# Expert outputs stored at their token's place by GpSimd, read back by plain loads

### What is the reference?

```python
x = x + _L0_xattn_ref(ctx_512, _layernorm(x), ...)   # graph attention, 2 rounds
x = x + _L0_ffn_ref(_layernorm(x), ...)              # the sparse mixture
x = x + _L1_xattn_ref(ctx_512, _layernorm(x), ...)   # learned graph from a top-k of similarities
x = x + _L1_ffn_ref(_layernorm(x), ...)              # causal attention, then a 32-expert mixture

def _L0_ffn_ref(hidden_states, w_router, w_gate, w_up, w_down):
    x = hidden_states.reshape(-1, 256)                       # 1024 tokens
    probs = softmax(x @ w_router)
    top_vals, top_idx = top_k(probs, 2)
    out = zeros_like(x)
    for e in range(8):
        w_e = sum(where(top_idx == e, top_vals, 0.0), axis=-1)
        g = x @ w_gate[e] * 0.5
        u = x @ w_up[e]
        h = silu(g) * u @ w_down[e] * 0.25                   # 256 -> 512 -> 256
        out = out + w_e[:, None] * h
    return out
```

### Which lines change?

TensorE's small products carry a third column group, the `kind` of a row (0 empty, 1 the token's first expert, 2 its second), which ScalarE writes into `token`. From it VectorE works out a second index, `put_id`: the place in `y_rows` of that token and kind, or one of 384 spare rows for an empty row. The store in the loop is then an indirect one by GpSimd, and the 16 gathers become 8 plain loads by SyncE, two to each graph. `wo_g` is loaded without a wait for the tokens.

```diff
-        token = sb_sparse("token", [P, K0 * T, 2 * TILES], BF16)
+        token = sb_sparse("token", [P, K0 * T, 3 * TILES], BF16)
...
-        y_rows = nc.dram_tensor("y_rows", (TILES * P, D), F32, kind="Internal").ap()
+        y_rows = nc.dram_tensor("y_rows", (SLOTS + 3 * P, D), F32, kind="Internal").ap()
...
-            def store_rows(j):
-                sp.wait_ge(S["y_copied"], j + 1)
-                sp.dma_start(y_rows[j * P:j * P + P, :], yg[:, j % 3, :]).then_inc(S[f"y_out{j % 3}"], 16)
-
-            for j in range(TILES):
-                store_rows(j)
+            for par in range(3):
+                sp.wait_ge(S[f"y_out{par}"], 16 * len(range(par, TILES, 3)))
+            for b in range(B):
+                for k in range(K0):
+                    rows = y_rows[(k * T + NT * b) * P:(k * T + NT * b + NT) * P, :]
+                    sp.dma_start(ytok[:, k, NT * b:NT * b + NT, :], rows.rearrange("(u p) c -> p u c", p=P)
+                                 ).then_inc(S[f"tok_in{b}"], 16)
...
-            sp.wait_ge(S["tok_in7"], 16 * K0)
             load_output(0)
...
                     if n % T == 0:
                         pe.wait_ge(S["place_done"], n // T + 1)
-                    mm = pe.matmul(bank[2][:, 0:2 * TILES], hot[:, n, :], token[:, n, :],
+                        pe.wait_ge(S["kind_done"], n // T + 1)
+                    mm = pe.matmul(bank[2][:, 0:3 * TILES], hot[:, n, :], token[:, n, :],
                                    start=n == 0, stop=n == K0 * T - 1)
...
             copy_sim_features(1)
+            act.wait_ge(S["hot_done"], 1)
+            for k in range(K0):
+                act.activation(token[:, k * T:k * T + T, 2 * TILES:], tile_hot[:, k * T:k * T + T, :], ACT.Copy,
+                               scale=float(k + 1)).then_inc(S["kind_done"], 1)
...
+            def put_rows(j):
+
+                pool.wait_ge(S["y_copied"], j + 1)
+                pool.indirect_dma_start(
+                    out=y_rows, out_offset=bass.IndirectOffsetOnAxis(ap=put_id[:, j:j + 1], axis=0),
+                    in_=yg[:, j % 3, :], in_offset=None).then_inc(S[f"y_out{j % 3}"], 16)
+
+            pool.wait_ge(S["put_done"], 1)
             for j in range(3, TILES):
                 gather_rows(j)
                 if j - 1 < len(WQK_PARTS):
                     low_weights(0, j - 1)
-            for par in range(3):
-                pool.wait_ge(S[f"y_out{par}"], 16 * len(range(par, TILES, 3)))
-            for t in range(T):
-                for k in range(K0):
-                    pool.indirect_dma_start(
-                        out=ytok[:, k, t, :], out_offset=None, in_=y_rows,
-                        in_offset=bass.IndirectOffsetOnAxis(ap=slot[:, k, t:t + 1], axis=0)).then_inc(S[f"tok_in{t}"], 16)
+                if j >= 5:
+                    put_rows(j - 5)
+            for j in range(TILES - 5, TILES):
+                put_rows(j)
...
-                dve.tensor_copy(slot[:], at_f[:]).then_inc(S["slot_done"], 1)
...
-                chain.link(dve.tensor_copy(low_id[:], bank[2][:, 0:TILES]))
-                dve.scalar_tensor_tensor(row_id[:], bank[2][:, TILES:2 * TILES], float(P), low_id[:], ALU.mult, ALU.add
-                                         ).then_inc(S["idx_done"], 1)
+                chain.link(dve.tensor_copy(ids[:], bank[2][:, 0:3 * TILES].rearrange("p (m j) -> p m j", m=3)))
+                low, high, kind = (ids[:, m, :] for m in range(3))
+                dve.scalar_tensor_tensor(row_id[:], high, float(P), low, ALU.mult, ALU.add).then_inc(S["idx_done"], 1)
+                dve.scalar_tensor_tensor(unused[:], kind, 0.0, before[:, P + TILES + P + 1:], ALU.is_equal, ALU.mult)
+                chain.link(dve.scalar_tensor_tensor(low, high, float(P), low, ALU.mult, ALU.add))
+                chain.link(dve.scalar_tensor_tensor(low, kind, float(T * P), low, ALU.mult, ALU.add))
+                dve.scalar_tensor_tensor(put_id[:], low, -float(T * P), unused[:], ALU.add, ALU.add
+                                         ).then_inc(S["put_done"], 1)
...
-                dve.wait_ge(S[f"tok_in{t}"], 16 * K0)
+                dve.wait_ge(S[f"tok_in{t // NT}"], 16 * K0)
```

More of the change, by code:

```diff
@@ L41 @@
 ROUND = float(2 ** 23)
-SPARE = 122
+SPARE = 186
 F32 = mybir.dt.float32
@@ L222, in build @@
         sb_sparse("ahead", [P, 2 * HC * (REP + 1) * HD])
-        before = sb_sparse("before", [P, P + TILES + P + 1])
+        before = sb_sparse("before", [P, P + TILES + P + 1 + TILES])
         ones = sb_sparse("ones", [P, P])
@@ L228, in build @@
         chosen = marks[:].rearrange("p e t -> p t e")[:, 0:T, :]
-        spread = sb_sparse("spread", [P, 3, T, E0])
+        spread = flat(actT)[:, (K0 * T + E0) * TILES:(K0 * T + E0) * TILES + 3 * T * E0].rearrange(
+            "p (j t e) -> p j t e", j=3, t=T)
         pick = sb_sparse("pick", [P, T, E0])
@@ L237, in build @@
         at_row = sb_sparse("at_row", [P, K0 * T])
-        low_id = sb_sparse("low_id", [P, TILES])
+        ids = sb_sparse("ids", [P, 3, TILES])
         row_id = sb_sparse("row_id", [P, TILES], I32)
+        unused = sb_sparse("unused", [P, TILES])
+        put_id = sb_sparse("put_id", [P, TILES], I32)
         owner = sb_sparse("owner", [P, TILES])
@@ L242, in build @@
         last = sb_sparse("last", [P, 2, T])
-        slot = sb_sparse("slot", [P, K0, T], I32)
         w_tok = sb_sparse("w_tok", [P, K0, T])
@@ L304, in build @@
             "xg_in0", "xg_in1", "xg_in2", "y_out0", "y_out1", "y_out2",
-            *(f"tok_in{t}" for t in range(T)),
+            *(f"tok_in{b}" for b in range(B)),
             "att_in", "wqk_in", "wv_in", "wo_in", "moe_in0", "moe_in1",
@@ L310, in build @@
             "ctx_in", "ind_in", "x_lead", "x_var", "x_base", "x_rms", "ind_done", "zero_done", "wa_done", "row_zeroed",
-            "chosen_done", "earlier_done", "count_ready", "slot_done", "owner_done", "place_done", "idx_ready", "idx_done", "rows_out",
+            "chosen_done", "earlier_done", "count_ready", "owner_done", "hot_done", "kind_done", "put_done", "place_done", "idx_ready", "idx_done", "rows_out",
             "xg_turned", "xgT_copied", "gate_ready", "up_ready", "gact_done", "hid_done",
@@ L1757, in router0 @@
                 dve.scalar_tensor_tensor(at_row[:], at_tile[:], -float(P), flat3(at_f[:]), ALU.mult, ALU.add)
-                chain.link(dve.tensor_tensor(tile_hot, bcast(before[:, P:P + TILES], 1, K0 * T), bcast(at_tile[:], 2, TILES),
-                                             ALU.is_equal))
-                dve.tensor_scalar(token[:, :, 0:TILES], tile_hot, before[:, P + TILES + P:], None, ALU.mult)
+                dve.tensor_tensor(tile_hot, bcast(before[:, P:P + TILES], 1, K0 * T), bcast(at_tile[:], 2, TILES),
+                                  ALU.is_equal).then_inc(S["hot_done"], 1)
+                dve.wait_ge(S["hot_done"], 1)
+                dve.tensor_scalar(token[:, :, 0:TILES], tile_hot, before[:, P + TILES + P:P + TILES + P + 1], None, ALU.mult)
                 for k in range(K0):
-                    dve.tensor_tensor(token[:, k * T:k * T + T, TILES:], tile_hot[:, k * T:k * T + T, :],
+                    dve.tensor_tensor(token[:, k * T:k * T + T, TILES:2 * TILES], tile_hot[:, k * T:k * T + T, :],
                                       bcast(before[:, P:P + T], 2, TILES), ALU.mult)
@@ L2134 @@
     causal[:, P:] = np.triu(np.full((P, P), 1e9, np.float32), 1)
-    before = np.zeros((P, P + TILES + P + 1), np.float32)
+    before = np.zeros((P, P + TILES + P + 1 + TILES), np.float32)
     before[:, :P] = np.triu(np.ones((P, P), np.float32), 1)
@@ L2140 @@
     before[:, P + TILES + P] = np.arange(P, dtype=np.float32)
+    before[:, P + TILES + P + 1:] = SLOTS + B * N + np.arange(P)[:, None] + P * (np.arange(TILES)[None] % 3)
     ind = np.zeros((TR, GH, 2), np.float32)
```

### What did one profiled run look like?

One profiled execution on the slowest core, in us unless ns is written; L12 is line 12 of the kernel. 1 busy time (PEld: TensorE's weight loads), 2 busy tenths in 40 slices (PEclk: granted clock), 3 DMA queues, 4 the chain that ended last, 5 costly groups with the idle time before them and its releaser, 6 DMA issues.

```text
span 1105.1 us, 20158 instructions
## 1 busy us (share of the span) xinstructions
PE 1008.7 (91%) x5934; PEld 823.0 (74%) x5934; DVE 868.7 (79%) x2639; ACT 614.3 (56%) x1746; POOL 423.4 (38%) x365
## 2 busy tenths in 40 slices
PE   4797877999995489999999999999999999999997
PEld 2454545466663368999999999999887888888886
DVE  6999996577763889877777867777878888888877
ACT  4789983533332377777786777777952222222221
POOL 5788892611113433333332333312422233233221
PEclk9869887699998689999999999999999999999999
DMA  9700003111111311010101000000010111111111
GB/s 294 247 1 2 1 2 110 29 44 48 48 34 58 120 39 49 1 40 1 48 1 40 12 24 1 1 1 2 15 30 23 49 43 47 52 43 43 57 43 38
DMA packets 50258, 49.23 MB, mean 45 GB/s; under 512 B 5024, under 2 KB 43488, under 8 KB 50176
## 3 DMA queue, kind: packets, MB, share of 16 engines
q1 hardware_dynamic: 47024, 41.74, 11.8%
q0 software_dynamic: 1872, 5.11, 1.7%
q10 hardware_dynamic: 1280, 1.38, 0.5%
HBM read 43.10 MB, written 5.11 MB: 44 GB/s over the span
## 4 chain that ended last, share of the span: by engine, by line
PE 72%; DVE 10%; POOL 8%; ACT 4%; issue 4%; DMA 1%; SPq 0%; DVEq 0%; ACTq 0%; POOLq 0%
PE bank L57 13%; PE bank L58 13%; PE bank L59 13%; PE bank L954 6%; PE bank L975 5%; PE bank L849 4%; PE bank L857 4%; PE bank L876 4%; PE bank L964 3%; POOL rest L1411 3%; PE bank L976 2%; POOL alpha L1414 2%; POOL ytok L1506 1%; DVE alpha L1614 1%; PE bank L643 1%
## 5 line engine op out<-in xcount | busy, mean ns | idle before, releaser
L1476 POOL TENSOR_TENSOR rot_s<-swap,rq 128x512 f32<-128x512 f32 x64 | 88.5, 1383 | 194.8 <-ACT swap L1258 194.7
L1134 ACT ACTIVATE silu<-bank 128x512 f32<-128x512 f32 x66 | 39.5, 599 | 175.2 <-PE bank L59 175.2
L2049 DVE TENSOR_TENSOR o_ring<-bank,o_ring 128x256 fp32r<-128x256 f32 x128 | 54.3, 424 | 80.1 <-ACT o_ring L1287 78.7
L1271 ACT ACTIVATE prob<-prob,pmin 128x128 f32<-128x128 f32 (+1 forms) x256 | 113.3, 447 | 5.5 <-DVE pmin L2030 5.5
L954 PE MATMUL bank<-kv,norm 128*128 128x128 f32 (+1 forms) x512 | 106.0, 330 | 6.9 <-DVE norm L2023 6.8
L1872 DVE SCALAR_TENSOR_TENSOR xs<-bank,wt,xs 128x256 f32<-128x256 f32 x264 | 109.0, 476 | 0.1
L1432 POOL TENSOR_TENSOR gate_r<-gate_w,gate_r 128x256 fp32r<-128x256 f32 x31 | 36.4, 1175 | 177.3 <-ACT gate_r L1127 177.3
L1287 ACT ACTIVATE o_ring<-bank 128x256 fp32r<-128x256 f32 x128 | 48.4, 378 | 76.3 <-PE bank L976 76.2
L57 PE MATMUL bank<-wo_r,o_ring 128*128 128x256 f32 x256 | 82.4, 322 | 0.0
L1850 DVE TENSOR_TENSOR hidf<-silu,bank 128x512 f32<-128x512 f32 x66 | 45.4, 688 | 46.4 <-ACT silu L1134 44.8
L2042 DVE TENSOR_SCALAR prob<-prob,pinv 128x128 f32<-128x128 f32 (+1 forms) x256 | 77.1, 343 | 4.6
(11 more groups left out here) (300 smaller groups left out, 3080.6 us busy)
## 6 DMA issues: line engine op xcount, KB each, us to landing
gate_w<-in_Wg SPq DMA_DIRECT2D x33, 128.0 KB, 2.1
up_w<-in_Wu SPq DMA_DIRECT2D x33, 128.0 KB, 2.2
down_w<-in_Wd SPq DMA_DIRECT2D x33, 128.0 KB, 2.3
w_all<-in_w_gate SPq DMA_DIRECT2D x8, 512.0 KB, 10.5
w_all<-in_w_up SPq DMA_DIRECT2D x8, 512.0 KB, 10.4
w_all<-in_w_down SPq DMA_DIRECT2D x8, 512.0 KB, 10.6
wq_g<-in_Wq SPq DMA_DIRECT2D x4, 1024.0 KB, 5.5
wo_g<-in_Wo SPq DMA_DIRECT2D x4, 1024.0 KB, 5.3
```

The lines of the kernel that those rows point to most:

```text
L1271: ins = act.activation(prob[:, u % 4, nt * P:nt * P + (nt + 1) * P], prob[:, u % 4, nt * P:nt * P + (nt + 1) * P], ACT.Exp, bias=pmin[:, u ...
L1476: pool.tensor_tensor(rot_s[:, m % 2].rearrange("p (b n) -> p b n", b=2), swap[:, m % 2].rearrange("p (b n) -> p b n", b=2), bcast(tab[:, 1 ...
```

### How fast was the old version?

| | |
|---|---|
| time, median of 3 (lowest, highest) | 1106.51 us (1106.11, 1109.37) |
| profiled execution, its own time | 1106.92 us |
| its span | 1105.1 us |
| TensorE (PE) busy | 1008.7 us, 91% |
| VectorE (DVE) busy | 868.7 us, 79% |
| ScalarE (ACT) busy | 614.3 us, 56% |
| GpSimd (POOL) busy | 423.4 us, 38% |
| chain that ended last: PE, DVE, POOL, ACT | 72%, 10%, 8%, 4% |
| 16 gathers of `ytok`, first and last start | 348.2 us, 367.5 us |
| 16 gathers of `ytok`, duration of one | 0.95 us |

### Did it help?

New time over old: 0.9970, so close to no change.

The changed kernel takes 1103.91 us, median of 11 runs (1102.15 to 1105.57), against 1106.51 us (1105.85 to 1109.37, 11 runs) for the kernel before: a ratio of 0.9970 with a 95% interval of 0.9962 to 0.9978, that is 3.3 us less, between 2.4 and 4.2 us. (The two medians differ by 2.6 us, the two means by 3.2 us; the ratio and its interval come from all the runs.) The prediction put 0.70 on a change within 0.3%, and the ratio stands on that edge. The span of the profiled execution is 1101.0 us against 1105.1 us.

A forecast was written before the change was run, and what follows sets the result against it. TensorE was taken to pace the tile loop and attention, VectorE the stretch behind the loop. From 1106.5 us, 1.3 (VectorE early) and 0.8 (output weights) were subtracted, giving 1104.4 us, range 1101.8 to 1106.6.

The forecast's parts named there:

- a change within 0.3%: Whole kernel: time within 0.3% of before, chance 0.70; faster by over 0.3% had 0.24, slower 0.06.
- The start of the loop: Before the tile loop: two new ScalarE copies stand ahead of the token copy, so the loop begins and ends about 0.6 us later.
- The first sum: Behind the tile loop: last put lands at 349.6, two loads at 352.6, so the first weighted sum starts 0.3 us later.
- The way to the slower side: Behind the loop: indirect store lands much later than a gather, say 3 us, delaying all behind it; 1107.5 us; slower 0.06.
- The waits of the second and third sum: Behind the loop: waits of 1.39 and 0.4 us go, leaving VectorE 1.1 to 1.5 us early.
- The output weights: Before attention: loaded about 17 us sooner, ScalarE's 3.02 us wait goes, but only some 0.8 us reach TensorE.
- Attention at TensorE's pace, keeping the gain: Behind the changed stretch: attention runs at TensorE's pace and keeps the gain of 1.3 and 0.8 us, giving 1104.4 us.

### Why was the prediction right, and where it was not?

**The main cause.** Behind the tile loop VectorE carries the path: it adds each token's two expert rows, measures and normalises them, and TensorE can go on only then. Before, GpSimd issued 16 gathers of the rows, one every 1.25 us, two to a token tile, so VectorE waited 1.39 us before the second tile's sum and 0.4 us before the third's. Now the rows are stored at their token's place inside the tile loop and read back by eight plain loads, and VectorE waits once, for the first. From the copy of the last tile's result to TensorE's first query products it took 23.9 us instead of 26.0, and to the first attention scores 40.6 instead of 42.5 us. With half of the gathers left out of the old kernel (its outputs then lack each token's second expert), and neither puts nor plain loads in it, the query products came after 22.9 us and the scores after 39.7 us: the gathers' pace was the cause. The rest of the 3.3 us measured is the clock: the old kernel lost 1.7 us to one fall of TensorE's clock at the start of the last mixture (717.1 us from first scores to end in three traces), the new one did not (715.4 us in three).

**The start of the loop, forecast 0.6 us later: this step failed.** The two index copies that ScalarE makes before the loop were put on the path in full. They took 0.60 us, and yet from the router's logits to the first tile's products it took 19.42 instead of 19.34 us, 0.08 more. ScalarE had an idle stretch behind them. Timeline of the old kernel's second trace, ScalarE among the similarities:

```profile
201.84 0.38 ACT L1339 ACTIVATE sim<-bank 128x256 f32<-128x256 f32 x1 [0.34 <-PE bank L567]
```

and of the new kernel, its index copies and the same place:

```profile
196.54 0.60 ACT L1362 ACTIVATE token<-actT 128x184 bf16<-128x184 f32 x2
...
201.06 0.38 ACT L1342 ACTIVATE sim<-bank 128x256 f32<-128x256 f32 x1
```

TensorE comes to the later similarity products only behind the small index products, and ScalarE waited for it. In the new kernel it comes later to the same place and has no wait there. The rows read before the loop showed ScalarE last in the chain, but not that it had waited shortly before.

**The first sum, forecast 0.3 us later, as the net of that 0.6 and a gain of 0.3: the net failed with the step above, the gain was near, by two misses that cancel.** It came 0.2 us sooner after the last copy (6.74 against 6.94 us). The put landed 2.4 us after its issue, where 3.2 was forecast from the gathers; the first loads took 3.6 us to VectorE's sum, where the forecast had 3, an estimate for which it named no row. Against a plain store the put costs 0.55 us, once: with plain stores in the new kernel (its sums are then of wrong rows) the scores came after 40.03 us instead of 40.58. The way to the slower side, a put that lands 3 us late, did not come.

**The waits of the second and third sum, forecast to go: right.** Forecast was VectorE 1.1 to 1.5 us early with the late loop counted in, which is 1.7 to 2.1 us from the last copy; measured 2.1 us at the first query products.

**The output weights, forecast 0.8 us: right for the wait alone, but nothing was left of it in sum.** ScalarE's wait of 3.02 us went. From VectorE's copy of the values to the first scores it took 11.3 us instead of 12.1, so 0.8 us of the wait reached TensorE. With the load held back until the sixth tile's sum in the new kernel, ScalarE waited 3.73 us and the scores came 0.63 us later (41.21 against 40.58 us). Left out of the forecast was what the early weights bring with them: GpSimd splits them at once, beside VectorE's mixing of the similarity tile, and that takes 1.91 instead of 0.88 us. TensorE's next products wait for the copy behind it, so this took 1.0 of the 2.1 us back. The two together cost 0.2 us: from the first query products to the first scores it took 16.7 us in the new kernel, and in the old kernel with nothing but the early weights, against 16.4 to 16.6 in three traces of the old. It could not be had back by order alone: issued later, the split collided with VectorE's next work (an addition of 1.64 instead of 0.69 us), and the scores came after 40.75 us.

**Attention at TensorE's pace, keeping the gain: right for the attention, incomplete for what follows.** The forecast's terms, 2.1 us in sum, stand against 1.93 us less 0.08, or 1.85 us, in the traces up to the first scores. That they are so near is in part luck: the late loop was 0.5 us too large, the collision of 1.0 us was not in the sum, and VectorE gained 0.2 us more by the first query products than forecast. Nor had it a term for the clock's fall of 1.7 us. The 1.85 us and this together are 3.6 us, inside the 2.4 to 4.2 us of the timed runs. So 1104.4 us lay within 0.5 us of the measured 1103.9 us, and yet nearly half of the traces' difference came from something it did not name: the number is better than its account. How many of the timed executions of the old kernel have that fall is open, as only three were traced. The timed ratios agree with its being there, within their intervals, for the change and for each of the five variants; without it the change would be at 0.9983, outside its 0.9962 to 0.9978.

### What carries over to other kernels?

A row of indirect loads by GpSimd has a pace (here 1.25 us each) that can be the limit where a fast reader stands behind it; where the place of each row is known earlier, put the indirection into a store inside a loop with slack, which costs its longer landing only once, and read back with few large loads. Before an added operation is charged to the path, look behind it for a wait on the same engine that can take it up. And when a wait on a big load goes, ask what the load's arrival starts on another engine, and whether that slows the one on the path: here it took back all that the missing wait gave.

### What did the runs show of the hardware that was not expected?

- A gather that landed in 2.6 to 3.1 us took up to 6.3 us when two loads of 1 MB were issued just ahead of it from another queue.
- An indirect put of 128 rows of 1 KB landed in 2.4 us and cost 0.55 us more than a plain store of the same rows (1.7 us).
- Two mixing operations of VectorE took 1.91 us instead of 0.88 beside one GpSimd operation of 1.26 us.
- At the same pause of TensorE of 1.8 us, some 440 us behind the changed stretch, the clock fell in three of three traces of the kernel before and in none of eight traces of the changed kernel and the variants; the fall was worth 1.7 us.
